# The written-out order of stages on five engines, changed to another order

## The chip, the cores and the metric

The kernel runs on the eight cores of one Trainium2 chip. Each core has a matrix engine (TensorE, PE in the profile), a vector engine (VectorE, DVE), an activation engine (ScalarE, ACT), GpSimd (POOL), and SyncE (SP), which here only issues DMAs. Every engine works through its own instructions in the order in which they were written; engines wait for one another through semaphores. All eight cores run the same program on their own share of the batch and never talk to one another. The time is the device time in microseconds of the slowest core.

## What is computed

The reference is one transformer block with modulated normalisations, for 16 sequences of 512 tokens with 256 channels; a core takes two of them, "element 0" and "element 1". Cut to what matters:

```python
sa, ca, ga, sb, cb, gb = six parts of silu(c) @ wmod      # per sequence; |ga|, |gb| at least 0.25
h = layernorm(x) * (1 + ca) + sa
q, k, v = rmsnorm(h @ Wq), rmsnorm(h @ Wk), rmsnorm(h @ Wv);  g = h @ Wg
gt = log_sigmoid(h @ Wgt) / 16                             # one log-decay per head and token
o = chunked gated linear attention(q, k, v, gt)            # 16 heads, chunks of 64 tokens
x = x + ga * ((silu(g) * rmsnorm(o)) @ Wo)
h = layernorm(x) * (1 + cb) + sb
h_prev = h shifted by one token
xr, xk = mix of h and h_prev by mu_r, by mu_k
x = x + gb * sigmoid(xr @ W_r) * (square(relu(xk @ W_k)) @ W_v)
```

## The kernel before

Each element's input is four tiles of 128 tokens by 256 channels. Both elements live on the core at once, so every stage exists twice, and the stages of the two are interleaved. A stage is a small Python function per engine (`norm1`, `modulate1`, `queries`, ...). It holds the semaphore waits and the few instructions of that engine for that stage. `stage_orders()` lists, per engine, the (stage, element) pairs in the order in which they are to be issued, and `walk` calls them; a pair like `(("mix", 2), 0)` is part 2 of the stage `mix` for element 0. The order is written out, with nothing that rearranges it later. What stands late in a list waits for everything ahead of it on the same engine, also where its own inputs are long there.

In order of time, a core does this:

- Loads, all issued by SP at the start (L450 to L468): `c`, the input of element 0 in two halves, the columns of `wmod` for the first modulation, the decay weights `Wgt`, the input of element 1 (L456), `Wq`, `Wk`, part of `wmod`, `Wv`, `Wg` (L461), the rest.
- First normalisation. `norm1_stats` on DVE (statistics, L1216, four tiles, then aggregation, L1203), `norm1` on ACT (the reciprocal root, L652 and L654) and on DVE (L1207, four tiles). PE transposes the result (L852, in `modulate1`), after sixteen products with two columns each for the modulation's columns (`first_columns`, L870). ACT applies the modulation (L665) and DVE splits the result into a high and a low part (L1267, L1269).
- `logit_weights` on DVE waits for `Wgt` and splits it (L1195, L1197). `arg_constants` are sixteen constant rows that DVE fills in between other work (L1256). `round_weights` rounds a projection's weights on ACT (L659) and takes the rest on DVE (L1230).
- Projections on PE, each as six products of split operands (L844, L933, L896 for the decay logits). ACT turns the logits into log-decays and DVE accumulates and splits them in the seven `decay_parts`; SP copies the split rows to other partitions (L501), scatters the queries (L488) and later the rows of the exponents (L510).
- Keys, key decays and chunk states, then the loop: for each of eight units (half of the heads, tile) and both elements, PE makes exponents, scores, cross and attend products, ACT exponentiates (L756), DVE multiplies (L1368). `raw_gates` and `second_modulation` are products with `wmod` at its start (L913, L860: sixteen products of two columns).
- Head norms and the output projection (`attention_out`, L1101). `keep_clock` is a run of products whose results nobody reads (L830).
- Second normalisation: `add_input`, `norm2_stats`, `norm2` on DVE (L1387, L1392, L1207), transposes on PE (`modulate2`, L852), modulation on ACT (L786). `token_shift` subtracts neighbouring tokens: half 0 on DVE, half 1 on POOL (both L419). `mix` on DVE (L1411): parts 0 and 1 make the operand of `ffn_keys`, parts 2 and 3 that of `receptance`.
- Feed-forward: `ffn_keys` (L1129), `receptance` and `ffn_out` (L1090) on PE, with `relu`, `sigmoid` and `split_operand` on ACT and DVE. `split_weights` on POOL (L593, L595) splits weights for the split products; part 1 is that of the gated value weights, needed by `ffn_out` of element 0.

## Time and profile before

| | |
|---|---|
| time, median of 3 runs | 133.65 us (132.93 to 134.28) |
| the profiled execution | 133.6 us |
| its span, slowest core (core 0) | 132.1 us |
| spans of the cores | 127.3 to 132.1 us |
| busy on core 0: PE, DVE, ACT, POOL | 118.6, 90.2, 68.7, 31.9 us |

The span runs from a core's first to its last instruction; the time of the execution also holds what lies around it. An engine's busy time is the sum over stages with different limits, so the share alone does not say what bounds a stage. The granted clock is the share of TensorE's full speed, 2.4 GHz: 0.50 is its lower level, 1.2 GHz, and the records also show 0.81 on most cores in the last 20 us.

### The profile page before, as it was taken

How to read it: one execution, taken by the hardware profiler on the slowest of the kernel's cores; microseconds unless marked ns; L12 is line 12 of the kernel's file. 1: busy time of each engine (PE TensorE's matmuls, PEld its weight loads, DVE VectorE, ACT ScalarE, POOL GpSimd, SP SyncE). 2: the span in 40 equal slices, each digit the busy share in tenths (PEclk: the TensorE clock that was granted, in tenths of full speed). 3: DMA queues.
4: the chain of work that ended last, by engine and by line, in shares of the span. 5: the costliest groups of instructions: out<-in, count | busy, mean ns of one | idle time of the engine just before them, and what ended most of it. 6: DMA issues, size and time to landing. Idle time of an engine off the chain costs nothing.

```text
span 132.1 us, 4362 instructions; the slowest of 8 cores (127.3 to 132.1 us)
## 1 busy us (share of the span) xinstructions
PE 118.6 (90%) x1589; PEld 79.3 (60%) x1591; DVE 90.2 (68%) x203; ACT 68.7 (52%) x130; POOL 31.9 (24%) x61
## 2 busy tenths in 40 slices
PE   0694999999998999999989999999999598999990
PEld 0254677889895777474444445546677242589980
DVE  5564999368997779586526545434699999783563
ACT  4711363896559994952475357438053641346600
POOL 5655600000000092000039980000000437000160
PEclk9998569999999999995999999999999999888887
DMA  1999999977766300000064000000000000000026
GB/s 16 185 286 316 269 311 348 364 286 262 174 114 102 52 15 5 0 5 2 17 192 133 7 5 0 5 5 5 0 2 0 0 0 0 0 0 5 0 103 214
DMA packets 10900, 12.57 MB, mean 95 GB/s; under 512 B 1968, under 2 KB 7808, under 8 KB 10880
## 3 DMA queue, kind: packets, MB, share of 16 engines
q1 hardware_dynamic: 10880, 12.30, 32.4%
q8 instruction: 13, 0.21, 0.7%
q14 instruction: 7, 0.06, 0.1%
HBM read 5.79 MB, written 1.05 MB: 52 GB/s over the span
## 4 chain that ended last, share of the span: by engine, by line
PE 76%; POOL 6%; issue 6%; ACT 4%; DVE 4%; POOLq 1%; DVEq 1%; ACTq 0%
PE ps L844 13%; PE ps L1090 10%; PE ps L1025 8%; PE ps L1101 5%; PE ps L933 4%; PE ps L852 4%; PE ps L1060 4%; PE ps L1010 4%; PE ps L1050 4%; PE ps L1080 3%; PE ps L830 3%; ACT k_buf L786 2%; PE ps L993 2%; PE ps L896 2%; PE ps L1075 2%
## 5 line engine op out<-in xcount | busy, mean ns | idle before, releaser
L1368 DVE TENSOR_TENSOR x_buf<-ps,x_buf 128x512 f32<-128x512 f32 x16 | 11.1, 691 | 12.6 <-PE ps L1025 10.2
L756 ACT ACTIVATE x_buf<-ps,kv_scale_log 128x512 f32<-128x512 f32 x16 | 10.9, 684 | 10.8 <-PE ps L1010 10.8
L830 PE MATMUL ps<-chunk_keep 128*128 128x512 bf16 x34 | 11.6, 504 | 4.5 <-DVE chunk_keep L1169 4.5
L1025 PE MATMUL ps<-q_masked,k_buf 64*64 64x256 f32 x128 | 11.7, 417 | 0.1
L830 PEld LDWEIGHTS ps<-chunk_keep 128*128 128x128 bf16 x35 | 4.2, 122 | 10.7 <-issue 9.2
L607 POOL COPY chunk_decay<-h_buf 128x224 f32<-128x224 f32 x4 | 2.2, 589 | 29.9 <-ACT h_buf L739 29.9
L419 POOL TENSOR_TENSOR q_masked<-k_buf 128x512 f32<-128x512 f32 x2 | 2.8, 1407 | 27.2 <-ACT k_buf L786 27.2
L852 PE MATMUL ps<-ident,x_buf 128*128 128x128 f32 x32 | 6.1, 341 | 3.1 <-DVE x_buf L1207 3.1
L1129 PE MATMUL ps<-q_masked,w_fk 128*128 128x512 f32 x16 | 7.7, 629 | 0.9 <-DVE q_masked L1411 0.9
L1256 DVE TENSOR_SCALAR arg_rhs<-mask_rhs,head_bias 128x512 bf16<-128x512 bf16 x16 | 6.3, 410 | 2.1 <-POOL head_bias L553 2.1
L852 PEld LDWEIGHTS ps<-ident,x_buf 128*128 128x128 f32 x32 | 4.9, 179 | 4.6 <-issue 4.1
L1411 DVE SCALAR_TENSOR_TENSOR q_masked<-q_masked,mu,k_buf 128x512 f32<-128x512 f32 x8 | 7.4, 978 | 0.2 <-DVE q_masked L419 0.2
L1060 PE MATMUL ps<-x_buf,v_pairs 64*32 64x64 f32 x512 | 7.5, 228 | 0.0
L1060 PEld LDWEIGHTS ps<-x_buf,v_pairs 64*32 64x32 f32 x512 | 4.8, 109 | 4.3 <-issue 4.3
L1010 PE MATMUL ps<-arg_rhs,arg_lhs 128*64 128x512 bf16 x32 | 7.0, 431 | 0.1
L1129 PEld LDWEIGHTS ps<-q_masked,w_fk 128*128 128x128 f32 x16 | 3.0, 196 | 5.0 <-issue 5.0
L445 POOL TENSOR_TENSOR k_buf<-k_buf,wmod_or_x 128x512 f32<-128x512 f32 x2 | 2.5, 1284 | 13.4 <-DVE k_buf L1434 13.4
L582 POOL TENSOR_TENSOR w_o_gated<-w_o,gate 128x512 f32<-128x512 f32 x1 | 1.3, 1274 | 17.8 <-ACT gate L690 17.8
L1025 PEld LDWEIGHTS ps<-q_masked,k_buf 64*64 64x64 f32 x128 | 3.6, 135 | 3.0 <-issue 2.0
L786 ACT ACTIVATE k_buf<-ps,mod_cols 128x512 f32<-128x512 f32 x4 | 2.9, 775 | 4.3 <-PE ps L852 4.3
L933 PE MATMUL ps<-w_v,h_hi 128*128 128x256 f32 x32 | 5.1, 282 | 0.0
L1374 DVE TENSOR_TENSOR late<-ps,late 128x512 f32<-128x512 f32 x4 | 2.8, 688 | 3.1 <-ACT late L764 3.1
(191 smaller groups left out, 295.1 us busy)
## 6 DMA issues: line engine op xcount, KB each, us to landing
q_masked<-state SPq DMA_DIRECT2D x1, 2048.0 KB, 10.2
q_masked<-state SPq DMA_DIRECT2D x2, 1024.0 KB, 8.9
wmod_or_x<-in_L_wmod SPq DMA_DIRECT2D x4, 256.0 KB, 6.9
q_masked<-late SPq DMA_DIRECT2D x16, 64.0 KB, 2.4
wmod_or_x<-in_L_attn_x SPq DMA_DIRECT2D x8, 128.0 KB, 2.5
out<-k_buf SPq DMA_DIRECT2D x3, 256.0 KB, 2.2
x_buf<-in_L_attn_x SPq DMA_DIRECT2D x2, 256.0 KB, 4.6
x_buf<-in_L_attn_x SPq DMA_DIRECT2D x1, 512.0 KB, 8.9
```

The source lines that it names most:

```text
L756: a.activation(probs[e][:, u % 2, :], bank(e, 2), ACT.Exp, scale=1.0 / GATE_NORM, bias=kv_scale_log[e][:, t:t + 1]).then_inc(decay_ready[e ...
L830: mm(dst, chunk_keep[:, 0:P], chunk_keep[:], start=True, stop=True)
L844: last = mm(dst, w[:, wp, k, half * P:(half + 1) * P], h_part(e, hp)[:, k, :], start=begin, stop=end)
L852: last = nc.tensor.transpose(bank(e, first_bank + half)[:, t * P:(t + 1) * P], src[:, t, half * P:(half + 1) * P], ident[:])
L933: last = mm(bank(e, t // 2)[:, (t % 2) * D:(t % 2 + 1) * D], h_part(e, h)[:, k, t * P:(t + 1) * P], w_v[:, w, k, :], start=begin, stop=end)
L1010: last = mm(bank(e, 2)[chunk_rows(c), :].rearrange("p (h n) -> p h n", h=HPH), arg_lhs[e][:, cols], arg_rhs[:, half * HPH:(half + 1) * HPH ...
L1025: last = mm(bank(e, r)[chunk_rows(c), 0:SCORE_COLS].rearrange("p (h n) -> p h n", h=GROUP), kT[e][chunk_rows(r), half, cols], q_masked[e][ ...
L1060: last = mm(place(e, t, q, c), v_pairs[e][chunk_rows(c), t, half * PAIRS + q].rearrange("p s d -> p (s d)")[:, parity * DH:parity * DH + 2 ...
L1090: last = mm(place(e, t), lhs[:, t * P:(t + 1) * P], w, start=begin, stop=end)
L1129: last = mm(bank(e, half), w_fk[:, k, half * P:(half + 1) * P], xkT[e][:, k, :], start=(k == 0), stop=(k == HALVES - 1))
L1368: v.tensor_tensor(part, scores_of(e), part, ALU.mult).then_inc(probs_ready[e], 1)
L1411: v.scalar_tensor_tensor(out=(xrT, xkT)[which][e][:, half, :], in0=shift_d[e][:, half, :], scalar=mu[:, which, half:half + 1], in1=h2T[e][ ...
```

## The change

`stage_orders()` returns other lists; no stage is added, removed or altered, and nothing outside these lists changes. On DVE `norm1` of element 0 stands ahead of the first constants and of `logit_weights`; `modulate1` of element 1 directly behind that of element 0; the `decay_parts` closer together; in the tail `mix` 0 and 1 of element 1 ahead of `mix` 2 and 3 of element 0. On ACT `round_weights` 1 moves behind `modulate1` of element 0, `round_weights` 3 ahead of `modulate1` of element 1, and the logits ahead of the queries. On PE the keys of element 0 come ahead of the queries of element 1, the key decays of element 0 ahead of the values of element 1, `second_modulation` and `raw_gates` ahead of the second element's first exponents, and some head norms and clock-keeping products elsewhere. On POOL the decay steps of element 0 come first, and `split_weights` 1 moves between the two token shifts. On SP the copy of the split decays comes ahead of the queries. Cut to its core, with what is most moved:

```diff
     return dict(
         sync=[
-            ("queries", 0), (("decay_parts", 6), 1), ("queries", 1), (("query_rows", 0), 0), (("query_rows", 0), 1),
-            (("query_rows", 1), 0), (("query_rows", 1), 1), (("attention_out", 0), 0), (("attention_out", 0), 1),
+            (("decay_parts", 6), 1), ("queries", 0), ("queries", 1), (("query_rows", 0), 0), (("query_rows", 0), 1),
+            (("query_rows", 1), 0), (("query_rows", 1), 1), (("attention_out", 0), 1), (("attention_out", 0), 0),
             ("ffn_out", 0), ("ffn_out", 1)],
         gpsimd=[
-            ("decay_products", 1), ("decay_products", 0), ("query_decays", 0), ("gated_outputs", 0), ("gated_outputs",
-            1), ("query_decays", 1), (("split_weights", 0), 0), (("split_weights", 2), 0), ("token_shift", 0),
-            ("token_shift", 1), (("split_weights", 1), 0), ("ffn_out", 0)],
+            ("decay_products", 0), ("query_decays", 0), ("decay_products", 1), ("query_decays", 1), ("gated_outputs",
+            0), (("split_weights", 0), 0), ("gated_outputs", 1), (("split_weights", 2), 0), ("token_shift", 0),
+            (("split_weights", 1), 0), ("token_shift", 1), ("ffn_out", 0)],
         scalar=[
-            ("norm1", 0), (("round_weights", 0), 0), ("norm1", 1), (("round_weights", 1), 0), ("modulate1", 0),
-            ("modulate1", 1), ("queries", 0), (("round_weights", 3), 0), ("decay_logits", 1), (("round_weights", 2), 0),
...
+            ("norm1", 0), (("round_weights", 0), 0), ("norm1", 1), ("modulate1", 0), (("round_weights", 1), 0),
+            (("round_weights", 3), 0), ("modulate1", 1), (("round_weights", 2), 0), ("decay_logits", 1), ("queries", 0),
...
-            1), (("relu", 0), 0), (("split_operand", 0), 1), (("relu", 0), 1), (("split_operand", 1), 1), (("relu", 1),
-            1), (("relu", 1), 0), (("split_operand", 2), 0), (("split_operand", 3), 0), ("sigmoid", 0),
+            1), (("relu", 0), 0), (("relu", 1), 0), (("relu", 0), 1), (("split_operand", 0), 1), (("split_operand", 1),
+            1), (("relu", 1), 1), (("split_operand", 2), 0), (("split_operand", 3), 0), ("sigmoid", 0),
...
         tensor=[
-            ("modulate1", 0), ("modulate1", 1), ("decay_logits", 0), ("queries", 0), ("decay_logits", 1), ("queries",
-            1), ("keys", 0), ("values", 0), ("keys", 1), ("values", 1), ("key_decays", 0), ("key_tokens", 0),
-            ("decay_products", 0), ("key_decays", 1), ("decay_products", 1), ("key_tokens", 1), ("gate_products", 0),
+            ("modulate1", 0), ("modulate1", 1), ("decay_logits", 0), ("queries", 0), ("decay_logits", 1), ("keys", 0),
+            ("queries", 1), ("values", 0), ("keys", 1), ("key_decays", 0), ("decay_products", 0), ("values", 1),
+            ("key_tokens", 0), ("decay_products", 1), ("key_decays", 1), ("gate_products", 0), ("key_tokens", 1),
             ("chunk_products", 0), ("gate_products", 1), ("chunk_products", 1), (("exponents", 0), 0), (("scores", 0),
-            0), (("exponents", 0), 1), (("scores", 0), 1), ("raw_gates", 0), ("second_modulation", 0), (("cross", 0),
+            0), ("second_modulation", 0), ("raw_gates", 0), (("exponents", 0), 1), (("scores", 0), 1), (("cross", 0),
...
-            (("cross", 2), 0), (("exponents", 3), 0), (("attend", 2), 0), (("head_eps", 0), 1), (("scores", 3), 0),
...
-            (("scores", 6), 0), (("cross", 5), 1), (("exponents", 6), 1), (("attend", 5), 1), (("scores", 6), 1),
...
-            (("attend", 7), 0), (("head_norm", 0), 1), (("cross", 7), 1), (("head_norm", 1), 0), (("head_eps", 1), 1),
+            (("scores", 6), 0), (("head_norm", 0), 1), (("cross", 5), 1), (("exponents", 6), 1), (("attend", 5), 1),
...
+            (("head_eps", 1), 0), (("attend", 7), 0), (("cross", 7), 1), (("head_eps", 1), 1), (("head_norm", 1), 0),
             (("attend", 7), 1), (("attention_out", 0), 0), (("attention_out", 1), 0), (("head_norm", 1), 1),
-            (("keep_clock", 5), 0), (("attention_out", 0), 1), (("attention_out", 1), 1), ("modulate2", 0),
+            (("attention_out", 0), 1), (("keep_clock", 5), 0), (("attention_out", 1), 1), ("modulate2", 0),
             (("keep_clock", 10), 0), ("modulate2", 1), ("ffn_keys", 0), ("ffn_keys", 1), ("receptance", 0),
             ("receptance", 1), ("ffn_out", 0), ("ffn_out", 1)],
         vector=[
-            (("arg_constants", 0), 0), ("norm1_stats", 0), ("logit_weights", 0), (("arg_constants", 1), 0), ("norm1",
-            0), ("first_modulation", 0), ("norm1_stats", 1), (("round_weights", 0), 0), ("norm1", 1), ("modulate1", 0),
-            (("arg_constants", 2), 0), (("round_weights", 1), 0), (("arg_constants", 3), 0), ("modulate1", 1),
-            ("head_constants", 0), (("round_weights", 3), 0), ("decay_logits", 1), (("round_weights", 2), 0),
-            ("query_sums", 0), (("arg_constants", 4), 0), (("decay_parts", 0), 1), (("decay_parts", 1), 1),
-            (("decay_parts", 2), 1), (("decay_parts", 3), 1), (("decay_parts", 4), 1), (("value_copies", 0), 0),
...
-            1), 1), (("norm2_stats", 0), 1), (("norm2_stats", 1), 1), ("token_shift", 0), ("norm2", 1), (("mix", 0), 0),
-            (("mix", 1), 0), (("mix", 2), 0), ("token_shift", 1), (("mix", 0), 1), (("mix", 3), 0), (("mix", 1), 1),
-            (("mix", 2), 1), (("ffn_squares", 0), 0), (("ffn_squares", 0), 1), (("mix", 3), 1), (("split_operand", 0),
...
+            ("norm1_stats", 0), ("norm1", 0), (("arg_constants", 0), 0), (("arg_constants", 1), 0), ("first_modulation",
+            0), (("arg_constants", 2), 0), ("logit_weights", 0), ("norm1_stats", 1), (("round_weights", 0), 0),
+            ("norm1", 1), ("modulate1", 0), ("modulate1", 1), (("round_weights", 1), 0), (("arg_constants", 3), 0),
+            ("head_constants", 0), (("arg_constants", 4), 0), (("arg_constants", 5), 0), (("round_weights", 3), 0),
+            ("decay_logits", 1), (("decay_parts", 0), 1), (("arg_constants", 6), 0), (("round_weights", 2), 0),
+            (("decay_parts", 1), 1), (("decay_parts", 2), 1), (("decay_parts", 3), 1), (("arg_constants", 7), 0),
+            (("decay_parts", 4), 1), (("decay_parts", 5), 1), (("decay_parts", 6), 1), (("arg_constants", 8), 0),
+            (("value_copies", 0), 0), ("key_tokens", 0), (("value_copies", 1), 0), (("arg_constants", 9), 0),
...
+            (("norm2_stats", 0), 1), (("norm2_stats", 1), 1), ("token_shift", 0), ("norm2", 1), (("mix", 0), 0),
+            (("mix", 1), 0), ("token_shift", 1), (("mix", 0), 1), (("mix", 1), 1), (("mix", 2), 0), (("ffn_squares", 0),
+            0), (("mix", 3), 0), (("ffn_squares", 1), 0), (("mix", 2), 1), (("mix", 3), 1), (("ffn_squares", 0), 1),
...
             1)],
     )
```

## Rows read from the trace of the kernel before

**Rows 1.** the list of cores: span, mean granted TensorE clock

```profile
core 0: 132.1 us, clock 0.931
core 1: 129.0 us, clock 0.945
```

**Rows 2.** the page, the chain that ended last: share of the span by engine

```profile
PE 76%; POOL 6%; issue 6%; ACT 4%; DVE 4%; POOLq 1%; DVEq 1%; ACTq 0%
```

**Rows 3.** timeline of DVE, core 0, first 20 us (columns: start, length, ...)

```profile
11.49 0.23 DVE L1195 CAST w_gt<-w_gt 128x128 fp32r<-128x128 f32 x1 [1.67 <-DMA w_gt<-in_L_attn_Wgt]
...
12.36 1.39 DVE L1207 TENSOR_SCALAR x_buf<-x_buf,ln_mv,rstd 128x256 f32<-128x256 f32 x4
...
13.81 1.39 DVE L1216 BATCH_NORM_STATS2 ln_stats<-x_buf 128x6 f32<-128x256 f32 x4
...
16.48 1.38 DVE L1207 TENSOR_SCALAR x_buf<-x_buf,ln_mv,rstd 128x256 f32<-128x256 f32 x4 [0.22 <-ACT rstd L654]
```

**Rows 4.** by line, core 0, SP's loads of element 1 and Wv, Wg

```profile
L456 SPq DMA_DIRECT2D x_buf<-in_L_attn_x x1: 469/469/469, 4.0 to 4.0; - x1
...
DMA to landing us min/median/max: 8.9/8.9/8.9
...
L461 SPq DMA_DIRECT2D q_masked<-in_L_attn_Wv x1: 975/975/975, 6.5 to 6.5; - x1
...
DMA to landing us min/median/max: 10.8/10.8/10.9
```

**Rows 5.** timeline of PE, core 0, first 21 us

```profile
9.37 1.84 PE L870 MATMUL ps<-c_silu,wmod_or_x 128*128 128x2 f32 x16
...
20.59 1.10 PE L844 MATMUL ps<-h_hi,w_q 128*128 128x512 f32 x4
```

**Rows 6.** timelines of PE, DVE and SP, core 0, 30 to 49 us

```profile
40.31 0.63 PE L963 MATMUL ps<-ident,k_buf 128*128 128x128 f32 x4 [0.23 <-ACT k_tail L712]
...
48.45 0.68 DVE L1342 TENSOR_TENSOR late<-late,h_buf 128x512 f32<-128x512 f32 x1
...
30.35 6.61 SPq L488 DMA_DIRECT2D q_masked<-late  x8
```

**Rows 7.** timeline of PE, core 0, 100 to 115 us

```profile
100.91 2.32 PE L830 MATMUL ps<-chunk_keep 128*128 128x512 bf16 x10
104.63 1.38 PE L852 MATMUL ps<-ident,x_buf 128*128 128x128 f32 x8 [1.40 <-DVE x_buf L1207]
106.26 5.39 PE L1129 MATMUL ps<-q_masked,w_fk 128*128 128x512 f32 x12 [0.25 <-DVE q_masked L1411]
112.33 2.36 PE L1129 MATMUL ps<-q_masked,w_fk 128*128 128x512 f32 x4 [0.67 <-DVE q_masked L1411]
```

**Rows 8.** timeline of POOL, core 0, 102 to 112 us

```profile
102.77 1.57 POOL L419 TENSOR_TENSOR q_masked<-k_buf 128x512 f32<-128x512 f32 x1 [23.87 <-ACT k_buf L786]
...
108.89 1.07 POOL L593 CAST w_k<-w_fv_gated 128x512 fp32r<-128x512 f32 x1
110.10 1.53 POOL L595 TENSOR_TENSOR w_k<-w_fv_gated,w_k 128x512 fp32r<-128x512 f32 x1
```

**Rows 9.** timeline of DVE, core 0, 103 to 113 us, single instructions

```profile
103.66 0.83 DVE L1207 TENSOR_SCALAR x_buf<-wmod_or_x,ln_mv,rstd 128x256 f32<-128x256 f32 x1 [0.22 <-ACT rstd L777]
...
110.43 1.75 DVE L1411 SCALAR_TENSOR_TENSOR q_masked<-q_masked,mu,k_buf 128x512 f32<-128x512 f32 x1
...
112.10 0.74 DVE L1411 SCALAR_TENSOR_TENSOR q_masked<-q_masked,mu,k_buf 128x512 f32<-128x512 f32 x1
```

**Rows 10.** core 1: timeline of PE, then two windows (engines' busy us, granted clock)

```profile
102.84 8.80 PE L1129 MATMUL ps<-q_masked,w_fk 128*128 128x512 f32 x16 [0.25 <-DVE q_masked L1411]
...
99.90:103.30 3.40, 1.84 (x9) 1.10 (x10) 3.18 (x8) 2.10 (x3) 1.01 (x1) 1.00 0.00 0
103.30:106.70 3.40, 3.40 (x5) 1.33 (x4) 3.23 (x5) 0.84 (x2) 2.28 (x3) 0.50 0.00 0
```

**Rows 11.** core 7: a window of 58 to 65 us, same columns

```profile
58.50:65.30 6.80, 6.80 (x146) 3.06 (x150) 3.73 (x9) 1.38 (x2) 0.00 (x0) 0.50 0.04 11
```

More of the change, by code:

```diff
@@ L57, in stage_orders @@
+            (("split_weights", 1), 0), ("token_shift", 1), ("ffn_out", 0)],
         scalar=[
-            ("norm1", 0), (("round_weights", 0), 0), ("norm1", 1), (("round_weights", 1), 0), ("modulate1", 0),
-            ("modulate1", 1), ("queries", 0), (("round_weights", 3), 0), ("decay_logits", 1), (("round_weights", 2), 0),
-            ("queries", 1), ("keys", 0), (("value_copies", 0), 0), (("value_copies", 1), 0), ("keys", 1),
-            (("value_copies", 0), 1), (("value_copies", 1), 1), ("key_tails", 0), ("key_tokens", 0), ("scale_logs", 0),
@@ new lines, in stage_orders @@
+            ("queries", 1), (("value_copies", 0), 0), (("value_copies", 1), 0), ("keys", 0), ("keys", 1),
+            ("decay_products", 0), (("value_copies", 0), 1), ("key_tails", 0), (("value_copies", 1), 1), ("key_tokens",
+            0), ("key_tails", 1), ("scale_logs", 0), ("key_scale", 0), ("decay_products", 1), ("key_tokens", 1),
+            ("scale_logs", 1), ("key_scale", 1), ("kv_copies", 0), ("silu_table", 0), ("gates", 0), ("gates", 1),
+            ("kv_copies", 1), ("exp_table", 0), (("exponents", 0), 0), ("query_eps", 1), (("exponents", 0), 1),
@@ L90, in stage_orders @@
[L90 to L92 removed]
+            (("scores", 6), 0), (("head_norm", 0), 1), (("cross", 5), 1), (("exponents", 6), 1), (("attend", 5), 1),
+            (("scores", 6), 1), (("cross", 6), 0), (("exponents", 7), 0), (("attend", 6), 0), (("scores", 7), 0),
@@ new lines, in stage_orders @@
+            ("scale_logs", 1), ("key_scale", 1), ("query_decays", 1), (("chunk_states", 0), 0), (("chunk_states", 1),
+            0), (("chunk_states", 0), 1), ("second_modulation", 0), (("chunk_states", 1), 1), (("probs", 0), 0),
+            (("arg_constants", 15), 0), ("query_eps", 1), (("probs", 0), 1), (("probs", 1), 0), (("probs", 1), 1),
+            ("raw_gates", 0), (("probs", 2), 0), (("probs", 2), 1), ("gate_signed", 0), ("query_eps", 0), (("probs", 3),
+            0), (("probs", 3), 1), (("probs", 4), 0), (("heads_out", 0), 0), (("probs", 4), 1), (("heads_out", 0), 1),
```

48 lines of the change are left out of this document (19 added, 29 removed).

## The prediction

> **What bounds the kernel now.** I read five views, in this order. The list of cores first: the time is that of the slowest of eight, and here that is core 0, with 132.1 us of span and a mean granted clock of 0.931, while core 1 needs 129.0 [rows 1]. The profiled execution took 133.6 us, so 1.5 us lie around the span; the median of the runs shown is 133.65, the same. All sums below are made on core 0's 132.1. Second, the chain that ended last: three quarters of it are TensorE matmuls [rows 2]. From about 20 us to 100 us PE works through its list almost without a hole, so a new order gains there only what it takes out of PE's few waits. Third, the timelines of the engines in the first 20 us: there the chain runs through DVE and PE waits. Fourth, the same around 100 to 115 us, where DVE, ACT and POOL pass the second normalisation and the token mix to one another and PE waits again. Fifth, windows with the granted clock, since a PE-bound stage pays for a low clock at once.
>
> **The start: a gain of 0.9 us.** DVE sits idle for 1.67 us until the logit weights land, splits them, and only then normalises element 0 at 12.36 [rows 3]; its statistics are long done. In the new order the normalisation comes first. But the queries need both elements, and what follows is a chain through element 1: its statistics start at 13.81, its normalisation at 16.48 [rows 3], the first query product at 20.59 [rows 5]. That chain keeps its length; the question is how early `norm1_stats` of element 1 can start. Two bounds: the input of element 1 is issued at 4.0 and lands 8.9 later, at 12.9 [rows 4]. And DVE still passes `first_modulation`, which waits for PE's sixteen column products, done at 9.37 + 1.84 = 11.21 [rows 5], then one constant and the logit weights, which together took 12.36 - 11.49 = 0.87 [rows 3]: with 0.2 for `first_modulation` itself about 12.3. The DMA is later, so the start moves from 13.81 to 12.9: **-0.9**. It is not the 1.67 us of the wait. Bounds: 0 (a core whose weights land early had no wait) and -1.67.
>
> On ACT, `round_weights` 3 (Wv) now stands ahead of `modulate1` of element 1. Wv lands at 6.5 + 10.9 = 17.4 on core 0 [rows 4]. The transposes which that `modulate1` needs follow a normalisation that starts 0.9 earlier, at 15.6, takes 1.38 and needs a last pair of transposes, so they end at about 17.3. I take nothing. Behind ACT's wait stand that `modulate1` and the logarithms of the decays, and PE's logits of element 1 wait for the first; but PE has some 2.8 us of queries of element 0 before it asks. Only a landing more than 2 us later shows; bound: +1.
>
> **The middle: -0.2 us.** PE's keys of element 0 move ahead of the queries of element 1, and the decays of element 0 ahead of the values of element 1. PE's one wait in this stage, 0.23 us for the key tails at 40.31 [rows 6], has values between it and its cause afterwards and goes. The decays need the last of the seven decay steps; in the new list these stand closer together on DVE, without the value copies among them, and their logarithms come ahead of the queries on ACT, so they end earlier too. On SP the copy of the split decays passes eight query DMAs of 6.61 us [rows 6]; those then land in the low forties, and DVE first needs them at 48.45 [rows 6]. POOL's decay copies of element 0 come ahead of those of element 1, whose input is later. These I cost at nothing; without their cover each costs what it overshoots, at most 1 us. The regrouped head norms before the output projection swap order without a new PE instruction: nothing, bound 0.4.
>
> **The tail: the mix.** Two edits meet. On DVE, `mix` 0 and 1 of element 1 (the inputs of its `ffn_keys`) come ahead of `mix` 2 and 3 of element 0. Before, PE waits 0.67 us at 112.33 for the second of them [rows 7]. That wait goes: **-0.67**.
>
> On POOL, the split of the gated value weights (`split_weights` 1: a cast and a subtraction) moves from behind the second token shift to between the two. It then starts where the first shift ends, 102.77 + 1.57 = 104.34 [rows 8], instead of at 108.89. What runs on DVE there? The normalisation of element 1, four instructions from 103.66, then `mix` 0. And POOL and DVE hold each other up: a `mix` takes 0.74 us alone and 1.75 beside POOL's subtraction, ending 0.55 after POOL does; the first normalisation takes 0.83 beside POOL's shift and ends at 104.49, again just behind it, where the four together would take 1.39 as at the start [rows 3, 9]. In the rows of POOL the cast takes 1.07 and the subtraction 1.53, DVE's turns included [rows 8]. The two take turns, one instruction each. So after the first tile come: the cast, a tile, the subtraction, two tiles, `mix` 0. DVE's share of 0.5 taken off each, POOL puts in 0.55 + 1.0 or so, less the gap between them: I take **+1.35**, between 0 (DVE is never held) and 2.6 (both in full). No cover hides it: PE already waits 1.40 us for these tiles at 104.63 and 0.25 us for `mix` 0 at 106.26 [rows 7], so `ffn_keys` starts at 107.6 relative to the old start.
>
> A rule of the Trainium skill bears on this (SBUF — State Buffer, section "SBUF: two separate sides"): VectorE and GpSimd share one pair of ports, the one that starts first holds it for a whole instruction, and VectorE needs it for two SBUF inputs or in a two-port mode. The 0.83 us of a tile with one tensor input says that the normalisation is held too. Were it not, only `mix` 0 would be held, and the result would lie towards the first rival.
>
> **The clock.** Between PE's ten clock-keeping products (100.91 to 103.23) and `ffn_keys` (106.26) stand only eight transposes [rows 7]. Core 0 keeps its clock there, but core 1 drops to a granted clock of 0.50, the 1.2 GHz level, for 3.4 us after a stretch of 3.4 us in which PE was busy for 1.84 [rows 10]; core 4 does the same, two of eight. The new order stretches the same few transposes over 1.35 us more. I expect most cores to drop now. Price: core 1's sixteen `ffn_keys` instructions take 8.80 us at one piece, core 0's first twelve 5.39, or 7.19 for sixteen [rows 7, 10], a difference of 1.6; I take **+1.4**, since part of the low stretch can fall ahead of the products. Bounds 0 and 1.7.
>
> **Sum**: 132.1 - 0.9 - 0.2 - 0.67 + 1.35 + 1.4 = 133.1 us of span, and with 1.5 around it 134.6 us. A measurement of this kernel can tell about 1% from no change; 134.6 is +0.7% on 133.65 and so within it, on the slow side.
>
> **Rivals.**
> 1. *POOL's split does not hold up the tail* (DVE passes its tiles while POOL waits, or POOL starts later). For it: nothing orders the two, and DVE issues the next tile before the last one ends. Against it: 0.83 and 1.75 us [rows 9]. Then the clock behaves as before too: 132.1 - 0.9 - 0.2 - 0.67 + 1.5 = 131.8 us. Only `mix` 0 held, by half a microsecond: 132.3.
> 2. *The tail is late but the clock stays.* Core 0 kept it through 3 us of little work. 134.6 - 1.4 = 133.2 us.
> 3. *Slower: the clock falls in the middle as well, for longer.* `second_modulation` (sixteen two-column products) moves to just behind the small chunk products, with only one exponent and one score product between. Before, it stands behind the large gate product, and yet core 7 is at 0.50 for 6.8 us right after it [rows 11]. If the slowest core is low there for 6.8 us, where core 0 was for 3.4, it pays half of 3.4: 134.6 + 1.7 = 136.3 us. It decides from 0.4 us more of low clock on, which puts the time past 135.0. Against it: the large gate product now follows `second_modulation`.
>
> **Chances.** Forecast 0.50 (its own range 133.8 to 135.5), rival 1 0.19, rival 2 0.19, rival 3 0.12. Faster by over 1% means below 132.3: most of rival 1 and the edge of rival 2, 0.19. Slower means over 135.0: rival 3 and a third of the forecast, with a late Wv or a clock that falls at full price: 0.30. Within 1%: 0.51. The range takes in rival 1's upper part and most of rival 3: 132.0 to 136.0.
>
> **What would show it.** Right: DVE's first normalisation before any w_gt instruction, at about 9; statistics of element 1 at 12.9 on a core like 0; POOL's cast right behind the first shift and a second normalisation of element 1 that takes over 2.5 us for its four tiles; `ffn_keys` without the wait in it; a clock of 0.50 in it on most cores. Wrong: the four tiles undisturbed, or clocks as before in the tail; then rival 1 or 2. A new PE wait between 22 and 50 us would mean that Wv, a query DMA or a decay step is late.

## The result, and the profile after

The changed kernel takes 137.0 us (median of four executions, 136.8 to 138.9), the kernel before beside it 134.0 (132.9 to 135.0). The ratio is 1.031, 95% interval 1.017 to 1.044, beside 1.023 for the medians. Here and below, ratios rest on the executions in which neither die was disturbed, two of the changed kernel's, and a dash stands where there were too few of them. The forecast was 134.6 us, on the slow side of no change; measured is slower, by 1.7% at the least by that interval, and 1 us above the upper end of the range. The profiled execution took 136.8 us, with a span of 135.3 on core 6.

The list of cores of the changed kernel (span, mean granted clock) answers to [rows 1]; the second line is the fastest core:

```profile
core 0: 131.9 us, clock 0.964
core 5: 129.7 us, clock 0.958
core 6: 135.3 us, clock 0.915
```

The spans cut at PE's first query product, first exponents, output projection and `ffn_keys`, from the starts and ends in the traces, in us:

| stage | before, core 0 | after, core 6 | difference | median of 8 cores, before | after |
|---|---|---|---|---|---|
| up to the first query product | 20.59 | 19.28 | -1.31 | 19.95 | 19.50 |
| projections, to the first exponents | 32.06 | 32.55 | +0.49 | 31.85 | 32.33 |
| loop, to the output projection | 38.39 | 39.23 | +0.84 | 37.64 | 38.18 |
| output projection | 9.16 | 9.70 | +0.54 | 9.22 | 9.69 |
| from there to `ffn_keys` | 6.06 | 7.45 | +1.39 | 6.06 | 7.44 |
| `ffn_keys` | 8.42 | 9.73 | +1.31 | 8.42 | 8.70 |
| rest | 17.39 | 17.38 | 0 | 17.40 | 16.91 |

The sum of the differences is 3.2 us, the difference of the spans, where the prediction's terms add up to 1.0. Two rows have nearly the same value on every core, the output projection and the row from there to `ffn_keys`. `ffn_keys` itself takes 7.1 us on three cores, 8.6 to 8.8 on four and 9.73 on core 6.

**The tail.** The timeline of PE, core 6 (start, length, instruction, idle time before it and what ended it), answers to [rows 7]:

```profile
101.47 2.32 PE L830 MATMUL ps<-chunk_keep 128*128 128x512 bf16 x10
105.19 0.41 PE L852 MATMUL ps<-ident,x_buf 128*128 128x128 f32 x2 [1.40 <-DVE x_buf L1207]
105.80 0.41 PE L852 MATMUL ps<-ident,x_buf 128*128 128x128 f32 x2 [0.20 <-DVE x_buf L1207]
107.22 1.09 PE L852 MATMUL ps<-ident,x_buf 128*128 128x128 f32 x4 [1.00 <-DVE x_buf L1207]
108.20 9.73 PE L1129 MATMUL ps<-q_masked,w_fk 128*128 128x512 f32 x16
```

And the timelines of POOL and DVE there, to [rows 8, 9]:

```profile
103.31 1.58 POOL L419 TENSOR_TENSOR q_masked<-k_buf 128x512 f32<-128x512 f32 x1 [26.18 <-ACT k_buf L786]
104.84 0.67 POOL L593 CAST w_k<-w_fv_gated 128x512 fp32r<-128x512 f32 x1
105.66 1.26 POOL L595 TENSOR_TENSOR w_k<-w_fv_gated,w_k 128x512 fp32r<-128x512 f32 x1
...
104.22 3.18 DVE L1207 TENSOR_SCALAR x_buf<-wmod_or_x,ln_mv,rstd 128x256 f32<-128x256 f32 x4 [0.22 <-ACT rstd L777]
```

POOL's cast and subtraction now lie beside DVE's four tiles, which take 3.18 us, and PE has two new waits, 0.20 and 1.00. `ffn_keys` has no wait within it any more, but on core 6 its sixteen products take 9.73 us.

**The start.** DVE, core 0, to [rows 3]: the normalisation is first, and the logit weights come between it and the statistics of element 1.

```profile
9.17 1.38 DVE L1207 TENSOR_SCALAR x_buf<-x_buf,ln_mv,rstd 128x256 f32<-128x256 f32 x4 [0.80 <-ACT rstd L654]
...
12.49 0.23 DVE L1195 CAST w_gt<-w_gt 128x128 fp32r<-128x128 f32 x1 [0.16 <-issue]
...
13.03 1.40 DVE L1216 BATCH_NORM_STATS2 ln_stats<-x_buf 128x6 f32<-128x256 f32 x4
...
15.71 1.56 DVE L1207 TENSOR_SCALAR x_buf<-x_buf,ln_mv,rstd 128x256 f32<-128x256 f32 x4 [0.22 <-ACT rstd L654]
```

**The loop and the output projection.** Here lies what the prediction did not expect. The timeline of PE, core 6, around the first moved `head_eps`, and at the output projection:

```profile
68.26 0.66 PE L1025 MATMUL ps<-q_masked,k_buf 64*64 64x256 f32 x8
70.63 0.71 PE L1075 MATMUL ps<-h_hi,ones 128*128 128x512 f32 x2 [1.71 <-issue]
...
91.06 1.97 PE L1101 MATMUL ps<-w_o_gated,late 128*128 128x256 f32 x8
93.33 1.96 PE L1101 MATMUL ps<-w_o_gated,late 128*128 128x256 f32 x8 [0.31 <-DVE late L1379]
```

PE stands still for 1.71 us with no semaphore to wait for ("issue"). Windows of the same core (busy us and instruction counts of PE, PEld, DVE, ACT, POOL, then granted clock, DMA share, GB/s) show what comes behind it, and how many matmuls PE had begun by then:

```profile
0.00:70.60 70.60, 61.24 (x921) 42.87 (x922) 52.24 (x133) 44.41 (x91) 17.59 (x50) 0.96 0.59 162
69.30:72.70 3.40, 2.07 (x58) 1.17 (x60) 1.15 (x2) 0.83 (x2) 3.00 (x4) 0.98 0.03 8
72.70:76.10 3.40, 3.40 (x19) 1.12 (x12) 1.38 (x2) 1.05 (x2) 3.00 (x4) 0.52 0.01 2
```

The clock falls to its lower level for 3.4 us right behind a stretch in which PE was busy for 2.07 of 3.4 us.

### The profile page after: what moved, and what is told of

Read it like the earlier page. It is cut to its first block, busy times and chain, and to the rows that moved or that the text cites. A ratio compares the mean times of both kernels' runs of the same rounds, so it can differ in the third digit from the quotient of the medians.

```text
span 135.3 us, 4362 instructions; the slowest of 8 cores (129.7 to 135.3 us)
## 1 busy us (share of the span) xinstructions
PE 119.1 (88%) x1589; PEld 79.2 (59%) x1591; DVE 90.5 (67%) x203; ACT 68.5 (51%) x130; POOL 30.6 (23%) x61
## 4 chain that ended last, share of the span: by engine, by line
PE 76%; DMA 7%; DVE 5%; issue 4%; ACT 3%; SPq 2%; POOL 1%; DVEq 0%; ACTq 0%; POOLq 0%
PE ps L844 13%; PE ps L1090 9%; PE ps L1025 7%; PE ps L1129 7%; DMA q_masked<-in_L_attn_Wq 7%; PE ps L933 5%; PE ps L1060 4%; PE ps L1101 4%; PE ps L1010 4%; PE ps L1050 4%; PE ps L1080 4%; DVE x_buf L1207 2%; PE ps L1075 2%; PE ps L993 2%; PE ps L896 2%
## 5 line engine op out<-in xcount | busy, mean ns | idle before, releaser
L1368 DVE TENSOR_TENSOR x_buf<-ps,x_buf 128x512 f32<-128x512 f32 x16 | 11.1, 691 | 14.6 <-PE ps L1025 11.7
L830 PE MATMUL ps<-chunk_keep 128*128 128x512 bf16 x34 | 9.5, 433 | 4.6 <-DVE chunk_keep L1169 4.5
L1025 PE MATMUL ps<-q_masked,k_buf 64*64 64x256 f32 x128 | 11.0, 413 | 0.0
L852 PE MATMUL ps<-ident,x_buf 128*128 128x128 f32 x32 | 5.5, 298 | 5.1 <-DVE x_buf L1207 5.0
L1129 PE MATMUL ps<-q_masked,w_fk 128*128 128x512 f32 x16 | 9.7, 777 | 0.0
L852 PEld LDWEIGHTS ps<-ident,x_buf 128*128 128x128 f32 x32 | 3.8, 151 | 7.1 <-issue 6.8
L1129 PEld LDWEIGHTS ps<-q_masked,w_fk 128*128 128x128 f32 x16 | 3.9, 253 | 5.3 <-issue 5.3
L1411 DVE SCALAR_TENSOR_TENSOR q_masked<-q_masked,mu,k_buf 128x512 f32<-128x512 f32 x8 | 6.3, 829 | 0.2 <-DVE q_masked L419 0.2
L933 PE MATMUL ps<-w_v,h_hi 128*128 128x256 f32 x32 | 5.7, 306 | 0.0
L409 DVE COPY v_pairs<-ps 128x256 f32<-128x256 f32 x8 | 3.0, 419 | 4.0 <-ACT late L702 3.9
L1420 DVE TENSOR_TENSOR h_lo<-h_buf,h_hi 128x512 fp32r<-128x512 f32 x4 | 2.6, 690 | 4.4 <-ACT h_hi L803 4.4
```

What stands on the lines that cost most here:

```text
L830: mm(dst, chunk_keep[:, 0:P], chunk_keep[:], start=True, stop=True)
L852: last = nc.tensor.transpose(bank(e, first_bank + half)[:, t * P:(t + 1) * P], src[:, t, half * P:(half + 1) * P], ident[:])
L933: last = mm(bank(e, t // 2)[:, (t % 2) * D:(t % 2 + 1) * D], h_part(e, h)[:, k, t * P:(t + 1) * P], w_v[:, w, k, :], start=begin, stop=end)
L1025: last = mm(bank(e, r)[chunk_rows(c), 0:SCORE_COLS].rearrange("p (h n) -> p h n", h=GROUP), kT[e][chunk_rows(r), half, cols], q_masked[e][ ...
L1129: last = mm(bank(e, half), w_fk[:, k, half * P:(half + 1) * P], xkT[e][:, k, :], start=(k == 0), stop=(k == HALVES - 1))
L1368: v.tensor_tensor(part, scores_of(e), part, ALU.mult).then_inc(probs_ready[e], 1)
```

## The experiments: which part of the lists costs

The lists fall into three parts that can be exchanged one by one: start and middle (up to the first exponents), loop (up to the output projection), tail.

```diff
# s1_start_middle: before.py, with all five lists as in the change up to the first exponents
# l1_loop:         ... from the first exponents to the output projection
# t1_tail:         ... behind the output projection
# m1_tail_split_late: t1_tail, and
-  ("token_shift", 0), (("split_weights", 1), 0), ("token_shift", 1)
+  ("token_shift", 0), ("token_shift", 1), (("split_weights", 1), 0)
```

> The kernel before, with the new lists only up to the first chunk states (start and projections); loop and tail as before. The prediction's terms for this part are -0.9 and -0.2: 132.9 us beside a before of 134.0, ratio 0.992. Theory 'tail': the start gains 0.3 to 0.9 on most cores, and a granted clock of 0.81 between 28 and 44 us, which the changed kernel shows on all eight cores and the one before does not, takes 0.3 to 0.5 back: 133.3 to 134.0, ratio 0.995 to 1.0. Rival 'projections': this clock is what the change loses, and it comes with the new start order: 135 or more, ratio over 1.008. If the 0.81 stretch is absent here, it belongs to the execution or to the later part of the lists.

> The kernel before, with the new lists only from the first exponents to the output projection (second_modulation, gates, head norms, keep_clock 5, and POOL's order of gated outputs). The prediction's terms here are 0 for the head norms with a bound of 0.4, and a fall of the clock in the middle as a rival: 133.6 to 134.4. Theory 'tail': the stretch of attention_out takes 9.7 us instead of 9.2, all else as before: +0.5, 134.5 us, ratio 1.003. Rival 'loop': the wait costs 0.5, and more or longer stretches at a granted clock of 0.50 between 52 and 90 us cost another 1 to 1.7 on the slowest core: 135.5 to 136.2, ratio over 1.011.

> The kernel before, with the new lists only behind the output projection: mix 0 and 1 of element 1 ahead on DVE, the relu order on ACT, and POOL's split of the gated value weights between the token shifts. The prediction's terms: -0.67 + 1.35 + 1.4 = +2.1. Theory 'tail': ffn_keys starts 7.4 us after the output projection instead of 6.06, on every core, and runs at a clock of 0.50 on most: 135.4 to 136.4, ratio 1.011 to 1.018. Rival 'loop' or 'projections': without the new middle the clock stays in ffn_keys, and only +0.7 shows: 134.7, ratio 1.005.

> As the tail alone, but POOL's split of the gated value weights stays behind the second token shift, as in the kernel before: only DVE's mix order and ACT's relu order are new. The prediction's term is -0.67 and nothing else: 133.3 us beside 134.0, ratio 0.995, ffn_keys 6.06 us after the output projection and without its wait. Rival: the wait goes on in another place (mix 2 and 3 of element 0 now come later and receptance waits for them): 134.0, ratio 1.0. A clock of 0.50 in ffn_keys on no more than three cores, as before.

| run | us | before, same runs | ratio (95%) |
|---|---|---|---|
| start and middle | 133.8 | 133.4 | - |
| loop | 135.8 | 133.4 | 1.012 (1.000 to 1.024) |
| tail | 136.1 | 133.4 | 1.011 (1.002 to 1.019) |
| tail, split late | 133.6 | 133.4 | - |

Start and middle change nothing that can be measured. Loop and tail lose about 1% each, the loop with an interval that just reaches no change, and the tail's loss goes with POOL's split. Here is core 3 of the tail, then of the tail with the split late (timelines of DVE and PE):

```profile
102.26 3.18 DVE L1207 TENSOR_SCALAR x_buf<-wmod_or_x,ln_mv,rstd 128x256 f32<-128x256 f32 x4 [0.22 <-ACT rstd L777]
...
106.25 8.61 PE L1129 MATMUL ps<-q_masked,w_fk 128*128 128x512 f32 x16 [0.25 <-DVE q_masked L1411]
```

```profile
102.75 1.80 DVE L1207 TENSOR_SCALAR x_buf<-wmod_or_x,ln_mv,rstd 128x256 f32<-128x256 f32 x4 [0.22 <-ACT rstd L777]
...
105.35 7.11 PE L1129 MATMUL ps<-q_masked,w_fk 128*128 128x512 f32 x16 [0.25 <-DVE q_masked L1411]
```

The four tiles take 1.80 us without POOL's split beside them, 3.18 with it: 1.38 us, by which `ffn_keys` starts later on every core. The granted clock of `ffn_keys` falls on all eight cores of the tail run and on one with the split late. The expected gain of the mix order stands in the second fence: 7.11 us where an undisturbed `ffn_keys` in the old order has 8.0 (the 0.67 of the wait among it). In the time of that run it does not show.

One run asked whether delay and clock are two things, and so two prices:

```diff
# k1_keep_tail: t1_tail, and
-  (("keep_clock", 10), 0), ("modulate2", 1)
+  (("keep_clock", 15), 0), ("modulate2", 1)
   # and in modulate2 of element 1, behind tile 1:
+  keep_clock(4, bank(1, 0))
```

> The new tail on the kernel before (POOL's split early), with nine more clock-keeping products in PE's waits for the second normalisation: five ahead of it and four behind its second tile. Nothing else starts later by them. Theory 'delay and clock' (the prediction's +1.35 and +1.4 are two things): ffn_keys still starts 7.4 to 7.5 us after the output projection, but runs at full clock on at least six cores, 7.1 to 8.0 us instead of 8.7: 134.0 to 135.0 us beside 135.5 to 136.1 without these products. Rival: the clock falls all the same, on five cores or more: 135.5 to 136.1.

It took 132.95 us beside 133.1, ratio 1.001 (0.996 to 1.005), 1 us under the range expected, although `ffn_keys` still starts 7.45 us behind the output projection. PE of core 3 (the added lines put `ffn_keys` at L1131):

```profile
101.25 3.40 PE L830 MATMUL ps<-chunk_keep 128*128 128x512 bf16 x15
104.97 0.41 PE L852 MATMUL ps<-ident,x_buf 128*128 128x128 f32 x2 [0.32 <-DVE x_buf L1209]
...
105.83 1.03 PE L830 MATMUL ps<-chunk_keep 128*128 128x512 bf16 x4
...
107.99 7.11 PE L1131 MATMUL ps<-q_masked,w_fk 128*128 128x512 f32 x16 [0.25 <-DVE q_masked L1413]
```

All eight cores keep their clock, 7.1 us each. So the clock is a loss of its own beside the delay, and products in the waits, which cost no time there, take it back.

## The experiments: what costs in the loop

The changed kernel with POOL's split put back tells how much is left beside the tail; two runs halve the loop's edits; a fourth tests a first idea, that SP's reloads of the input hold up PE. It loads one row of each tile and so leaves out the residual.

```diff
# u1_split_late: after.py with ("split_weights", 1) behind ("token_shift", 1)
# h1_head_norms: before.py with the head norms of the change; on PE
-  attend 2:0, head_eps 0:1, scores 3:0 ... attend 3:1, head_eps 0:0, scores 4:1 ... cross 4:0, exponents 5:0
+  attend 2:0, scores 3:0 ... scores 4:0, head_eps 0:0 ... attend 3:1, scores 4:1 ... cross 4:0, head_eps 0:1
-  head_norm 1:0, head_eps 1:1, attend 7:1
+  head_eps 1:1, head_norm 1:0, attend 7:1
   # head_norm 0:1 earlier, keep_clock 5 later, and the parts of ACT and DVE
# g1_second_modulation: before.py with the rest of the new loop order
# x2_no_reload: l1_loop, and
-  sp.dma_start(x1[e][:, t, :], x_tiles[e][:, t, :])
+  sp.dma_start(x1[e][0:1, t, :], x_tiles[e][0:1, t, :])
```

> The changed kernel with one edit undone: POOL's split of the gated value weights goes back behind the second token shift. Theory 'two causes' (the tail as predicted, and about 1.6 us that come with the new order of the loop): ffn_keys starts 6.06 us after the output projection again and keeps its clock on at least six cores, the loop stays as it is: 134.8 to 135.6 beside a before of 133.4 to 134.0, ratio 1.008 to 1.014. Rival 'tail alone': the loop's share was chance, and the undo brings the time to before's or under it, 133.0 to 133.8.

> The kernel before with only the head norms moved as in the change (head_eps, head_norm, query_eps, and keep_clock 5 behind the next product); second_modulation, gates and the reload order as before. Theory 'head norms': the output projection's stretch takes 9.7 us instead of 9.2, and PE's idle time in the loop rises from some 0.8 us to 1.5 to 1.9, at head_eps and the scores ahead of it: +1.2 to 1.6, 134.6 to 135.4, ratio 1.009 to 1.012. Rival 'second modulation': the loop's idle time stays at 0.8, only the +0.5 shows: 133.9 to 134.4, ratio 1.004.

> The kernel before with only the rest of the new loop order: second_modulation and raw_gates ahead of the second element's exponents, the gate copies, the order of the reloads of the input, POOL's gated outputs; head norms as before. Theory 'head norms': nothing, 133.4 to 134.0, ratio 1.0, PE's idle time in the loop 0.8. Rival 'second modulation': idle time 1.5 to 1.9 in the loop and more stretches at a clock of 0.50 behind second_modulation: 134.6 to 135.4, ratio over 1.009.

> The new loop order on the kernel before, and SP's eight reloads of the input (1 MB, between about 60 and 72 us) cut to one row each; that leaves out the residual of the attention, so the values behind it are others. Theory 'reload': PE's stalls at 66 to 74 us, for which no semaphore shows, are instructions that arrive late while the reload fills the DMA engines: PE's idle time in the loop falls from 1.9 to under 0.5 us, 134.0 to 134.6 us. Rival 'order': the stalls belong to the place of the instructions in PE's program and stay at 1.5 to 1.9 us: 135.3 to 136, as with the new loop order alone.

| run | us | before, same runs | ratio (95%) |
|---|---|---|---|
| change, split late | 135.65 | 134.1 | - |
| head norms | 136.9 | 134.1 | 1.012 (1.002 to 1.023) |
| rest of the loop | 133.85 | 134.1 | 0.999 (0.995 to 1.002) |
| loop, no reload | 134.1 | 134.1 | 1.007 (0.999 to 1.015) |

The undo gives back only a part, and by the times the loop's loss is that of the head norms: "two causes" holds, and within the loop "head norms". One number does not fit that theory: PE's idle time in the loop, in waits of over 0.15 us and as a mean of eight cores, was to stay at 0.8 us with the rest of the loop and is 1.23, as much as with the head norms alone (1.25; before 0.73). Core 2 of the run with the head norms, its slowest with 136.3 us, shows what a long stall does (waits of PE between 52 and 92 us: total, count, longest; then windows):

```profile
PE ps L1075 <- issue: 2.0, 1, 2.0
...
0.00:74.20 74.20, 64.63 (x921) 44.20 (x922) 51.75 (x133) 44.58 (x91) 19.04 (x51) 0.93 0.55 154
70.70:74.10 3.40, 1.59 (x58) 0.73 (x51) 1.51 (x3) 1.28 (x2) 3.26 (x4) 0.99 0.40 126
74.10:80.90 6.80, 6.58 (x71) 2.75 (x72) 1.89 (x3) 1.28 (x2) 4.89 (x6) 0.50 0.01 4
```

There is a stall of 2.0 us, behind it 6.8 us at the lower clock, and again PE stood at its matmul 921. That number is the key. I counted PE's matmuls in order of time in all 17 traces, those of the later runs included: every stall of over 0.6 us in the loop stands at matmul 797 or 798, or at 918 to 922, whatever instruction the order has put there. At the first place the old order has `head_eps` of element 1; the profile names a gate copy on ACT as what ended that wait. Here is the kernel before, core 4, up to a stall of 1.43 us:

```profile
0.00:66.80 66.80, 59.00 (x798) 41.18 (x798) 49.01 (x128) 41.86 (x87) 14.08 (x47) 0.97 0.56 156
```

What they have in common is a DMA. A DMA queue of the kind "instruction" (q8) brings 13 loads of 16 KB to each core, and on core 6 of the changed kernel one of them lands at 68.7, as the DMA view of 67.8 to 68.9 us has it (packets, MB, share of the DMA engines):

```profile
q8 instruction: 1, 0.02, 5.0%
```

The stall ends at 70.63, 1.9 us behind it. In the 17 traces 151 stalls of over 0.2 us at these places end 1.30 to 1.95 us behind the landing of such a load, the median 1.69. That these loads are PE's own code is an inference. The Trainium skill (Vector Engine (DVE) Microarchitecture Reference, section "Why there are multiple struct shapes") gives every instruction 64 bytes, so that 16 KB are, as an estimate, 256 of them. The traces agree: 124 matmuls with as many weight loads, the distance from 798 to 922, are 248.

So between two fixed places in its program PE works through small matmuls, 118 of them in 3.6 us, faster than the next load arrives. In the old order two long products, the `head_eps` pair of element 1, stand at 798, between the two places, and the pair of element 0 at 974. The change moves the first to 992 and the second to 922, so that no pair lies between any more. Stalls over 0.05 us, mean of eight cores of one trace, in us (the last row is a run told below):

| run | at 798 | at 922 | longest |
|---|---|---|---|
| before | 0.66 | 0.11 | 1.43 |
| change | 0.72 | 0.98 | 1.71 |
| change, split late | 0.94 | 0.76 | 2.08 |
| loop | 0.45 | 1.26 | 1.98 |
| head norms | 0.15 | 0.95 | 2.03 |
| rest of the loop | 0.88 | 0.33 | 1.20 |
| loop, no reload | 0.58 | 0.57 | 1.26 |
| change, both undone | 1.02 | 0.12 | 1.56 |

The two places together have 0.77 us before, 1.10 with the head norms alone, 1.21 with the rest alone, and 1.70 or 1.71 in the three runs with both. Put back in the changed kernel, the head norms leave 1.14. So the head norms raise the second stall, and the rest of the loop more the first, although its time stays. Without the reload the stall at 922 is 0.57 us, with it 0.76 to 1.26 in the four runs with both pairs moved. But the stalls are still there: that idea explains a part at most. This led to a theory of cover, which two runs test from both sides.

```diff
# e1_eps_back: h1_head_norms with one pair back, on PE
-  attend 2:0, scores 3:0 ... cross 4:0, head_eps 0:1, exponents 5:0
+  attend 2:0, head_eps 0:1, scores 3:0 ... cross 4:0, exponents 5:0
# c2_eps_cover: m1_tail_split_late, and on PE
-  attend 1:0, scores 2:0 ... attend 2:0, head_eps 0:1, scores 3:0 ... attend 3:1, head_eps 0:0, scores 4:1
+  attend 1:0, head_eps 0:1, scores 2:0 ... attend 2:0, head_eps 0:0, scores 3:0 ... attend 3:1, scores 4:1
   # with query_eps 0 behind probs 2:0 on DVE and behind exponents 1:1 on ACT
```

> The head norms moved as in the change, but the first of PE's head_eps pairs (element 1) back in its old place behind attend of unit 2. In all traces so far PE's stalls of the loop without a semaphore stand at the same two places of PE's program, its matmuls 798 and 922 in order of time, 1.4 to 1.9 us behind the landing of one of PE's 16 KB instruction loads. Theory 'cover': between these two places the old order has two products of 128x512 (0.9 us of PE time per pair) and the change has none, so the next block is asked for as late as before but used 0.9 us earlier. With the pair back the stall at 922 is 0.4 us or less, the idle time in the loop 0.6 to 1.0 us, and the output projection's stretch stays at 9.7: 133.9 to 134.6 us, ratio 1.003. Rival: the stall at 922 stays at 0.9 or more and the idle time over 1.3: 134.8 to 136, ratio 1.01.

> The new mix order with POOL's split late, and both head_eps pairs of the first half moved ahead in the loop: element 1's behind attend of unit 1, so that it runs ahead of PE's matmul 798, and element 0's behind attend of unit 2, so that it runs between 798 and 922. Theory 'cover': each pair hides 0.9 us of a late instruction load; stalls at 798 fall from 0.4 to 1.4 us to under 0.5, none at 922, idle time in the loop under 0.4 us; with the 0.67 to 0.9 us that the mix order gives in ffn_keys 132.0 to 133.0 us, ratio 0.985 to 0.992. Rival: the stalls follow the head_eps products wherever these stand (a semaphore that they wait for), idle time 0.8 or more: 133.2 to 133.8.

| run | us | before, same runs | ratio (95%) | at 798 | at 922 |
|---|---|---|---|---|---|
| one pair back | 133.4 | 133.1 | 1.004 (0.999 to 1.010) | 0.71 | 0.19 |
| both pairs ahead | 132.9 | 133.1 | 0.990 (0.984 to 0.996) | 0.00 | 0.22 |

With one pair back the stall at 922 falls from 0.95 to 0.19, but the one at 798 rises from 0.15 to 0.71, so that the two together fall by 0.2 us only. With a pair ahead of 798 as well, that stall is gone on all eight cores. PE's idle time in the loop is 0.63 us there and not under 0.4, as each core has a new wait of 0.27 for DVE. How much of the 1% is the cover's, and how much that of the mix order in the same run, was not separated. The run also settles the gate copy: that pair now runs at 62.1, ahead of the gate copies (64.96 to 66.97 on this core), with no such wait:

```profile
62.10 0.71 PE L1075 MATMUL ps<-h_hi,ones 128*128 128x512 f32 x2
```

The attribution to ACT was that of the nearest semaphore event.

## The experiments: the start, the output projection, the whole

```diff
# n1_norm_first: before.py, DVE's start alone
-  arg_constants 0, norm1_stats 0, logit_weights, arg_constants 1, norm1 0, first_modulation, norm1_stats 1
+  norm1_stats 0, norm1 0, arg_constants 0, arg_constants 1, first_modulation, logit_weights, norm1_stats 1
# o1_norm_back: e1_eps_back, and on PE
-  head_eps 1:1, head_norm 1:0
+  head_norm 1:0, head_eps 1:1
# u2_both_undone: after.py with the split late and all head norms as before
# b1_best: c2_eps_cover with ("keep_clock", 15) instead of ("keep_clock", 10)
```

> The kernel before with DVE's start alone as in the change: statistics and normalisation of element 0, the first constants and first_modulation ahead of the logit weights. The prediction's term is -0.9 (bounds 0 and -1.67): the first query product 0.9 us earlier, at 19.1 instead of a median of 20.0 over the cores, and 132.5 to 133.2 us. Rival: the landing of the input of element 1 and of the logit weights varies by more than that from core to core, most cores gain 0.2 to 0.3 us, and the time is the same: 133.4 to 134.1.

> As the run with the first head_eps pair back, and in addition PE's head_norm of element 1, first half, back ahead of the last head_eps pair; the other head norms stay moved. Theory: the 0.25 to 0.35 us wait inside the output projection (for DVE's product L1379) comes from this one product, which the change puts behind two products of 128x512; the stretch of the output projection falls from 9.7 to 9.2 us, and the time to before's, 133.0 to 133.8. Rival: it comes from head_norm of element 0's second half or from the order on ACT and DVE, and the stretch stays at 9.6 or more: 133.4 to 134.4.

> The changed kernel with both suspected causes undone: POOL's split behind the second token shift and all head norms as before. What stays new is the start, the middle, second_modulation and the mix order. Theory 'two causes carry all': ffn_keys 6.06 us behind the output projection, this in 9.2 us, idle time in the loop about 1.0 to 1.4 (a wait of 0.2 to 0.6 at the first exponents or scores included): 132.6 to 133.7 beside a before of 133.1 to 134.1, ratio 0.990 to 1.002. Rival 'the start takes a part': 134.5 or more, ratio over 1.005.

> The new mix order with POOL's split late, both head_eps pairs as cover of PE's instruction loads, and five more clock-keeping products in PE's first wait for the second normalisation (1.4 us): the version with the cover, whose clock still fell in ffn_keys on one core of eight. Expected: ffn_keys 7.1 us on all cores, no stall over 0.8 us in the loop, 131.8 to 132.8 us, ratio 0.983 to 0.992. Against it: the clock falls seldom in ffn_keys with the split late, so the products may bring nothing: then the ratio of the cover alone, 0.990.

| run | us | before, same runs | ratio (95%) |
|---|---|---|---|
| normalisation first | 132.6 | 133.1 | 1.000 (0.995 to 1.006) |
| head norm back | 133.3 | 132.7 | 1.003 (0.999 to 1.006) |
| change, both undone | 133.2 | 132.7 | 1.004 (0.999 to 1.009) |
| best | 131.6 | 132.7 | 0.988 (0.983 to 0.992) |

*The start.* The time stays, as the rival has it, but for another reason. In that run all eight cores fall to the lower clock at 15.8 to 18.1 us, behind PE's wait for element 1, as core 0 shows:

```profile
10.00:16.50 6.50, 4.50 (x34) 3.43 (x32) 5.45 (x22) 1.94 (x5) 4.08 (x14) 1.00 1.00 292
16.50:20.50 4.00, 4.00 (x14) 2.87 (x14) 3.79 (x10) 2.50 (x4) 0.00 (x0) 0.57 0.95 229
```

The kernel before has such a stretch too, on core 0 earlier and longer:

```profile
12.10:18.90 6.80, 5.99 (x21) 4.01 (x22) 6.37 (x23) 2.99 (x6) 2.85 (x9) 0.50 1.02 294
```

Over the other 16 traces, with the old start 86 of 96 cores are at the lower clock for a while before 21 us, but 63 of them only early: they fall between 11.1 and 14.4 and are back by 17.8, and begin the queries at 20.06 (mean). The 23 that are low later begin at 20.50, the 10 that never fall at 19.89. With the change's start 16 of 32 never fall and begin at 19.47, and 16 fall, all between 15.8 and 17.7, and begin at 20.46. So the new start gives 0.4 to 0.6 us where the clock holds, but half of the cores pay it back, and the mean over all is 19.96 against 20.15. Why the clock falls later with the new start was not tested.

*The output projection.* With the product back its stretch falls from 9.67 to 9.23 us (medians), as expected; but the time stays, since PE now waits 0.57 us for ACT at that product, some 4 us earlier (waits of PE, core 0):

```profile
PE ps L1080 <- ACT late L764: 0.6, 1, 0.6
```

So the wait was moved and not removed. Its cause may lie in the other head norms that stay moved, on PE, ACT or DVE; these were not taken apart.

*The whole.* With both causes undone the loss is gone. What is left of the change, the start, the middle, `second_modulation` and the mix order, brings nothing, though every stage that it was to shorten is shorter: without the lower clock or that of 0.81 the projections take 31.37 us instead of 31.82 (medians), `ffn_keys` 7.1 instead of 8.0. A new wait of 0.2 to 0.6 us at the first exponents or scores takes part of it back (core 5 of the start and middle alone):

```profile
PE ps L1025 <- ACT late L745: 0.6, 1, 0.6
PE ps L1010 <- ACT late L734: 0.3, 1, 0.3
```

*The best version* is 1.2% faster than the kernel before, and so faster than both. None of its cores falls to the lower clock in `ffn_keys`, which takes 7.1 us on six cores, and 7.5 and 7.7 on two with a clock of 0.81. Its interval overlaps that of the cover alone, so a gain by the five added products is not shown. The list of cores:

```profile
core 0: 129.5 us, clock 0.987
core 1: 126.7 us, clock 0.983
core 2: 129.5 us, clock 0.954
```

## Why the prediction went wrong, step by step

- **"The regrouped head norms before the output projection swap order without a new PE instruction: nothing, bound 0.4."** This is the step that failed. It looked for new instructions, and only near the output projection. The moved head norms alone cost 1.2% (1.002 to 1.023), some 1.6 us. Of it 0.5 us is the wait at the output projection, just over the bound. The rest lies in the loop, some 20 us earlier: the moved `head_eps` pairs were what PE had to do while its next instructions were on their way. Their move adds 0.3 us of stalls per core alone and 0.6 in the changed kernel (1.10 against 0.77, 1.70 against 1.14), and behind some of the long stalls the clock falls, for 3.4 us on core 6, the slowest. That these parts make up the whole 1.2% is not shown: the rest of the loop has as much idle time and loses nothing, and no run put the `head_eps` pairs back in the changed kernel by themselves. In the profiled execution loop and output projection carry 1.4 of the 2.2 us by which the span missed the forecast. The step failed earlier, too: "PE works through its list almost without a hole" passed over stalls of 0.46 to 1.43 us at 65 to 68 us that the trace of before has on six of eight cores.
- **The mix on POOL, +1.35.** Right in kind and size: 1.38 on every core, by the mechanism named; the four tiles take 3.18 us where over 2.5 was asked for. The tiles have one tensor input and are held all the same, 3.18 against 1.80 us for four.
- **The clock in `ffn_keys`, +1.4.** Right in kind, and too small on the slowest core: with the early split and no added products 13 of 16 cores fall there, with the split late 22 of 112. A core that is low for 3.4 us takes up to 8.8 us instead of 7.1, 1.7 more, the upper bound; but core 6 was low for 6.8 us and took 9.73, 2.6 more. Rival 1 (POOL holds nothing up) and rival 2 (late, but with the clock) are out; rival 2 is what the added products made.
- **The mix on DVE, -0.67.** Right: the wait is gone, 7.1 us instead of 8.0.
- **The start, -0.9.** Right in sign on the slowest core, -1.31, but by luck: core 0 of before was at the lower clock from 12.1 to 19.0, and core 6 of the change does not fall in the start at all. It is 0.4 to 0.6 where the clock holds and 0.2 on average, since the clock falls right ahead of the queries on half of the cores. The prediction had no clock in this stage.
- **The middle, -0.2.** The wait of 0.23 went, and 0.45 us with it, but a new one of up to 0.6 stands at the loop's start. That the stage is 0.49 us longer in the profiled execution comes from a granted clock of 0.81 on all cores between 28 and 44 us; the old order of this stage has it as well in later runs, on 30 of the 89 cores that do not fall lower in this stage, which then takes 32.84 us instead of 31.82 (medians). The Trainium skill (TensorE: Matmul & The Clock Gate, section "Part 1: The HAM clock gate") has this level as one that takes a whole die together. The traces differ, and they decide here: it comes on two neighbouring cores at once, mostly on all four of a die, but near the end of the run with one pair back on cores 0, 1, 4 and 5 alone.
- **Rival 3**, a low clock in the middle, is half right: there was one, but behind the stalls and not behind `second_modulation`. Behind `second_modulation` it falls in either order, on 10 of 48 cores in the new one and 26 of 88 in the old one, and the rest of the loop alone costs nothing (0.999).

## What to carry to other kernels

Before an order of instructions is called free, look at what the moved ones covered: on an engine with many short instructions a long one may be the time in which the next instructions arrive. A stall that stands at the same count of instructions in every order, and ends within a narrow range behind an instruction load (1.30 to 1.95 us here), is such a one; putting long work ahead of it took one of the two stalls away. And work moved off one engine's path can hold another through a shared port, with the clock of a third engine as a second price, which products in the waits saved here on all eight cores.

## What was not expected of the hardware

PE stood still at two fixed places of a straight program, for up to 2.08 us, with an instruction load landing 1.30 to 1.95 us before it went on. With 1 MB of other DMA at about that time the second stall was 1.26 us, without it 0.57 (one trace each). The name that the profile gives to the end of such a wait can be that of an unrelated semaphore.
